# Copying the K projection out of PSUM on VectorE instead of ScalarE, in a fused FFN, linear attention and FFN kernel

## What was changed

The two copies of the K projection from PSUM (`pA2`) to `kbK` are issued by VectorE instead of ScalarE. On VectorE they stand after the copies of `u0fm` and before the sum phiQ. On ScalarE the Relu that makes `mxb` from `kbQ` now stands directly behind the exponential, and the wait for `kbK` behind it. The semaphores keep their counts.

```diff
@@ VectorE, first stage
                     v.tensor_copy(u0fm[:, t % 2, 512:1024], tpB[:, 4:8, :].rearrange("p a b -> p (a b)")).then_inc(sU0fm, 1)
+                v.wait_ge(tK, t + 1)
+                v.tensor_copy(kbK[:, 0:512], pA2[:, 0:512]).then_inc(vKbK, 1)
+                v.tensor_copy(kbK[:, 512:1024], pA2[:, 512:1024]).then_inc(vKbK, 1)
                 if t >= 2:
                     v.wait_ge(dQT, SET * (t - 1))
                 v.wait_ge(sEQ, t + 1)
@@ ScalarE, first stage
                 ssync(e, e.activation(mnb[:, :], kbQ[:, :], AF.Relu, scale=-1.0))
                 e.activation(eb[:, :], mnb[:, :], AF.Exp, scale=-1.0)
-                e.wait_ge(tK, t + 1)
-                e.copy(kbK[:, 0:512], pA2[:, 0:512]).then_inc(vKbK, 1)
-                e.copy(kbK[:, 512:1024], pA2[:, 512:1024]).then_inc(vKbK, 1)
+                e.activation(mxb[:, :], kbQ[:, :], AF.Relu).then_inc(sEQ, 1)
                 e.wait_ge(vKbK, 2 * t + 2)
-                e.activation(mxb[:, :], kbQ[:, :], AF.Relu).then_inc(sEQ, 1)
                 e.wait_ge(vPhiQ, t + 1)
```

## What the kernel has to compute

```python
def ffn(x, weight):
    return jnp.einsum('bsi,oi->bso', x, jnp.sign(weight))

def attn(x, Wq, bq, Wk, bk, Wv, bv, Wo, bo):
    Q, K, V = (split into heads of x @ W.T + b)
    Q, K = elu(Q) + 1, elu(K) + 1
    KV = jnp.einsum('bhnd,bhne->bhde', K, V)
    out = jnp.einsum('bhnd,bhde->bhne', Q, KV)
    norm = jnp.einsum('bhnd,bhd->bhn', Q, K.sum(axis=2))[..., None] + EPS
    return (out / norm, heads merged) @ Wo.T + bo

x = x + 0.5 * ffn(layernorm(x), weight)
x = x + attn(layernorm(x), ...)
x = x + 0.5 * ffn(layernorm(x), weight)
```

## Baseline

| | |
|---|---|
| time, median of 3 runs | 2083.32 us (2082.28 to 2083.71) |
| profiled execution, its own time | 2084.25 us |
| span of its slowest core | 2082.6 us |
| spans of all cores | 2074.6 to 2082.6 us |
| mean granted TensorE clock, all cores | 0.992 to 0.993 |
| TensorE matmul busy | 1771.0 us (85%) |
| ScalarE busy | 1241.8 us (60%) |
| VectorE busy | 763.0 us (37%) |
| busy between 400 and 700 us: TensorE, ScalarE, VectorE | 274.18, 216.97, 109.70 us of 300 |

### Its profile

The page is one execution under the profiler, slowest core; times in us unless marked ns, Lnnn a source line. Parts: engine busy times, 40 slices in busy tenths (PEclk is TensorE's granted clock), DMA queues, the critical chain, the costliest instruction groups (busy, mean ns, idle before and its releaser), DMA issues.

```text
span 2082.6 us, 33065 instructions; the slowest of 8 cores (2074.6 to 2082.6 us)
## 1 busy us (share of the span) xinstructions
PE 1771.0 (85%) x10784; PEld 794.9 (38%) x10784; DVE 763.0 (37%) x2049; ACT 1241.8 (60%) x2025; POOL 147.5 (7%) x274
## 2 busy tenths in 40 slices
PE   0499999999999999999999998788888888888887
PEld 0233333333333333333333333334444444444443
DVE  2143343333433433433433433134443443443443
ACT  1367767777677777676777677544444444444443
POOL 1000000000000001000000000001001011011010
PEclk9999999999999999999999999989999999999999
DMA  8622222222222223222222222123333333333332
GB/s 181 122 66 88 90 67 88 90 66 89 90 66 88 89 67 119 74 82 89 67 89 89 67 88 69 46 102 117 112 127 117 112 127 115 114 126 114 117 123 80
DMA packets 134630, 199.34 MB, mean 96 GB/s; under 512 B 88384, under 2 KB 88384, under 8 KB 134464
## 3 DMA queue, kind: packets, MB, share of 16 engines
q0 software_dynamic: 32960, 109.08, 15.7%
q1 hardware_dynamic: 101504, 88.15, 13.9%
HBM read 104.87 MB, written 83.89 MB: 91 GB/s over the span
## 4 chain that ended last, share of the span: by engine, by line
ACT 39%; PE 30%; issue 18%; DVE 8%; DMA 3%; ACTq 1%; DVEq 1%; SPq 0%
PE pA L465 23%; DVE y2t L343 4%; ACT u1b L444 4%; PE pA L470 3%; ACT mnb L407 3%; ACT mxb L405 3%; ACT mnb L399 3%; ACT mxb L409 3%; ACT vb L418 3%; ACT u2b L450 3%; ACT nb L359 3%; DVE phiQ L314 2%; ACT r L358 2%; ACT kbQ L387 2%; ACT eb L400 2%
## 5 line engine op out<-in xcount | busy, mean ns | idle before, releaser
L465 PE MATMUL pA<-sw,u2fm 128*128 128x512 bf16 x1024 | 231.3, 379 | 76.3 <-DVE y2t L343 75.5
L476 PE MATMUL pA<-wv,u1fm 128*128 128x512 bf16 x1024 | 242.4, 379 | 37.7 <-ACT kbK L402 37.7
L476 PE MATMUL pA<-wk,u1fm 128*128 128x512 bf16 x1024 | 242.4, 379 | 18.3 <-ACT kbQ L387 18.3
L444 ACT ACTIVATE u1b<-y2t 128x1024 bf16<-128x1024 f32 x64 | 67.7, 1057 | 300.3 <-DVE y2t L343 300.3
L465 PE MATMUL pA<-wo,attnfm 128*128 128x512 bf16 x1024 | 235.7, 384 | 4.3 <-ACT attnfm L433 0.9
L465 PE MATMUL pA<-sw,u0fm 128*128 128x512 bf16 x1024 | 237.2, 385 | 0.0
L465 PE MATMUL pA<-wq,u1fm 128*128 128x512 bf16 x1024 | 233.7, 382 | 0.0
L314 DVE TENSOR_TENSOR phiQ<-eb,mxb 128x1024 bf16<-128x1024 bf16 x64 | 44.3, 693 | 424.2 <-ACT mxb L405 424.2
L465 PEld LDWEIGHTS pA<-sw,u2fm 128*128 128x128 bf16 x1024 | 95.6, 97 | 191.8 <-issue 85.9
L476 PEld LDWEIGHTS pA<-wv,u1fm 128*128 128x128 bf16 x1024 | 90.4, 97 | 152.4 <-issue 61.6
L343 DVE SCALAR_TENSOR_TENSOR y2t<-pA,y1in 128x1024 f32<-128x1024 f32 x64 | 78.3, 1224 | 190.5 <-PE pA L470 190.5
(11 more groups left out here) (120 smaller groups left out, 2397.9 us busy)
## 6 DMA issues: line engine op xcount, KB each, us to landing
xt<-x SPq DMA_DIRECT2D x64, 512.0 KB, 3.9
y1scr<-y1t POOLq DMA_DIRECT2D x64, 512.0 KB, 3.9
y1in<-y1scr POOLq DMA_DIRECT2D x64, 512.0 KB, 3.6
out<-y3t SPq DMA_DIRECT2D x64, 512.0 KB, 2.6
qscr<-qfm POOLq DMA_DIRECT2D x64, 256.0 KB, 3.2
qfin<-qscr POOLq DMA_DIRECT2D x64, 256.0 KB, 3.9
qfm<-phiQ SPq DMA_TRANSPOSE x512, 2.3
stg<-wfT SPq DMA_DIRECT2D x4, 512.0 KB, 8.7
```

The source lines that it names most:

```text
L444: e.activation(u1b[:, 0, :], y2t[:, tw % 2, :], AF.Square, accum_out=sq3b[:, :]).then_inc(sSq3, 1)
L465: mm = e.matmul(dst[:, h*512:(h+1)*512], lhs_fm[:, c*P:(c+1)*P], w_sb[:, c, h*512:(h+1)*512], start=(c == 0), stop=(last and c == 7))
L476: mm = e.matmul(dst[:, h*512:(h+1)*512], lhs_fm[:, c*P:(c+1)*P], w_sb[:, c, h*512:(h+1)*512], start=(c == 0), stop=(last and c == 7))
```

## On the chip

New time over old: 0.9669, so faster.

| | before | after |
|---|---|---|
| time, median | 2084.62 us | 2015.52 us |
| ratio, 95% interval | | 0.9669 (0.9658 to 0.9681) |
| span of the slowest core | 2082.6 us | 2015.8 us |
| mean granted TensorE clock, all cores | 0.992 to 0.993 | 0.990 to 0.995 |
| start of the second stage's matmuls, slowest core | 1348.7 us | 1278.9 us |

The kernel became 3.3% faster. Both medians are over all runs, 4 of 10 before and 1 of 9 after being slow ones (2161.32 to 2320.57 us and 2246.76 us); the medians of the fast runs are 2083.31 and 2014.01 us, and the ratio is theirs. The first stage ends 69.8 us earlier; the second stage takes about what it took (701.4 and 703.4 us from the first to the last start of its first matmuls, those on `kvz_sb`).

What follows compares the result with a forecast made beforehand. First stage bound by TensorE, held up by ScalarE at two places in each of 64 iterations; 0.25 + 0.83 us, counted as 1.03, times 64 is 66 us, so 2083 less 66 gives 2017 us, between 2005 and 2036.

Steps and rivals of the forecast that it cites:

- TensorE stops at two places that ScalarE holds up: First stage, each iteration: TensorE waits at the V projection for kbK, and 0.83 us before the key-value matmuls for vb.
- V starts about 0.25 us earlier: V projection: VectorE's first kbK copy, about 0.6 us, ends near 613.05, so V starts near 613.2 instead of 613.43.
- ScalarE's chain gains 1.07 us, TensorE 0.83 of it: Relu of kbQ starts near 612.80 instead of 613.87, vb comes 1.07 us earlier; key-value matmuls gain at most 0.83 us.
- The sum 0.25 + 0.83 = 1.08 us: TensorE's gain per first-stage iteration: 0.25 us at V plus at most 0.83 us before the key-value matmuls.
- The discount from 1.08 to 1.03 us an iteration: First stage: nearly both gates close together, so 1.03 us an iteration was counted; times 64, 66 us.
- The second stage does not change: Second stage: no change in its time; the whole gain of 66 us comes from the first stage.
- The way to the other side, a lower granted clock with less idle time: TensorE clock 0.93 instead of 0.99 adds about 1.3 us to 18 us of matmuls; about 2100 us; chance of slower 0.03.

## Afterwards

### Why the prediction was right

The main cause of the gain is that vb, ScalarE's last product of an iteration, now comes before TensorE asks for it, while the copy that opens the V projection comes a little earlier too. TensorE's waits for vb fell from 56.6 to 2.6 us over the kernel and those for kbK from 37.7 to 25.6 us: 66.1 us together, of the 66.8 us by which the span of the slowest core fell. The forecast was 2017 us, and 2015.52 were measured, 0.9669 of before (0.9658 to 0.9681).

- **"TensorE stops at two places that ScalarE holds up": right.** (It also waits 0.27 us an iteration for kbQ, which the prediction left out and the change leaves as it is: 18.3 and 18.6 us in all.) Both places were loaded alone, starting from the kernel after. With one more copy of 0.60 us (start to start) in front of kbK on VectorE, the kernel took 2051.82 us, 36 more. With one more Relu, 0.95 us start to start, in front of vb on ScalarE, it took 2067.21 us, 52 more. In that kernel ScalarE was 72% busy in the first stage, as it was before the change (216.97 of 300 us), and yet the addition was paid nearly in full. Its longest idle time, 2.7 us an iteration, lies ahead of the kbQ copies, where it waits for the Q projection; between the K projection and vb it is idle only for the 0.89 us in which it waits for phiQ.
- **"V starts about 0.25 us earlier": 0.18 us.** From the end of K to the start of V it was 1.12 us and is 0.94. The prediction's own times give 0.23 (613.43 less 613.2). The copy was put at 0.6 us, half of an evacuation of 1024 elements in 1225 ns; it takes 692 ns, so half of the elements is more than half of the time. The Trainium skill ("VectorE: DVE Perf Modes", the section on the TRN2 errata) gives a copy out of PSUM a fixed part beside one cycle an element where nothing speeds it up: 120 cycles on VectorE at 0.96 GHz, 172 on ScalarE at 1.2 GHz. An estimate from that page for 512 elements is 0.66 us and 0.57 us. The trace has 692 ns on VectorE, 5% more, and 568 to 590 ns on ScalarE, which agrees. So the move put the copy on the slower engine of the two; V still gained, because VectorE starts the copy 0.10 us behind the end of K, where ScalarE started it 0.41 us behind.
- **"ScalarE's chain gains 1.07 us, TensorE 0.83 of it": 1.18 and 0.91.** From the end of K to the end of vb it was 9.72 us and is 8.54. The Relu starts 0.40 us behind K, not 0.49, and vb is ready 0.24 us before the key-value matmuls. The 0.83 us, called the most that TensorE could win there, was exceeded because the matmuls now start 0.08 us before the modelled end of the S projection. The sum 0.25 + 0.83 = 1.08 us came out because two errors of 0.07 and 0.08 us cancel in 0.18 + 0.91 = 1.09, and that is luck. The discount from 1.08 to 1.03 us an iteration, for two gates that close nearly together, was not needed: measured is 19.58 less 18.50, 1.08 us; over 64 iterations that is 69 us, and the first stage did end 69.8 us earlier.
- **"The second stage does not change": right**, to 2 us of 701, measured on two different cores.
- **The way to the other side, a lower granted clock with less idle time, did not come.** TensorE's busy time rose from 274 to 289 us in 300, and the clock granted in those windows was 1.00 before and after. (Its price was also put a little high: 18 us of matmuls at 0.93 in place of 0.99 take about 1.2 us more, not 1.3.)

What the forecast did not say is how much the two parts of the change need each other. With the copies moved and the Relu left behind them, the kernel took 2079.13 us (0.9965 of before, 0.9945 to 0.9985): V started as early as in the full change, and the wait for vb, 0.94 us in place of 0.83, took most of it back. With the Relu moved and the copies left on ScalarE, an iteration took 19.62 us on an undisturbed core against 19.58: the wait for vb was gone, and V started 0.93 us later. Neither part alone is worth more than some 7 us; together they are worth 69.

### What to carry to other kernels

When one engine feeds another at two places of a loop, list both waits with what ends them, and sum the change at each: a gain at the first is only kept as far as the second allows. Here ScalarE, 72% busy, held up TensorE through the order of its work, and taking two operations off it paid only because the next operation in its order could then run at once and did not wait for the same data. Time an added or removed operation from start to start, not by its length, and don't halve the time of a large one to get that of a small one.

### What the runs showed of the hardware

In one kernel a core lost its clock behind a pause of TensorE in nearly every second iteration. In the kernel with only the Relu moved forward, TensorE's pause ahead of V is 1.5 us in one piece, where the kernel before had 0.57 us there and 0.83 us ahead of the key-value matmuls. On core 1, in all four runs, the mean granted clock was 0.967 to 0.969 and the span about 50 us over that of the other cores. Its timeline, in two neighbouring iterations:

```profile
610.42 3.44 PE L476 MATMUL pA<-wv,u1fm 128*128 128x512 bf16 x8 [1.53 <-ACT kbK L403]
...
631.70 1.89 PE L476 MATMUL pA<-wv,u1fm 128*128 128x512 bf16 x8 [1.52 <-ACT kbK L403]
```

And the same core in stretches of 2 us, where PEclk, the granted clock, is the number behind the busy times:

```profile
608.00:610.00 2.00, 0.90 (x10) 0.50 (x9) 0.09 (x1) 2.00 (x3) 0.00 (x0) 1.00 0.00 0
610.00:612.00 2.00, 1.57 (x5) 0.63 (x6) 0.60 (x1) 1.83 (x3) 0.00 (x0) 0.65 0.04 9
612.00:614.00 2.00, 2.00 (x6) 0.51 (x4) 0.00 (x0) 1.94 (x3) 0.00 (x0) 0.50 0.11 23
614.00:616.00 2.00, 2.00 (x9) 0.70 (x8) 1.36 (x3) 1.67 (x5) 0.00 (x0) 1.00 0.14 33
...
632.00:634.00 2.00, 2.00 (x10) 0.71 (x9) 0.00 (x0) 1.76 (x3) 0.00 (x0) 1.00 0.08 16
```

Behind the first pause the clock fell to 0.50, which is 1.2 of 2.4 GHz, and eight matmuls took 3.44 us in place of 1.89; behind the second, as long a pause, it did not fall. From 400 to 1000 us core 1 was granted 0.96, core 3 of the same run 1.00 with the same pauses. The Trainium skill ("TensorE: Matmul & The Clock Gate", Part 1) says that the clock has these two rates and goes by how busy TensorE has been of late; the trace agrees on the rates.

The timelines of the other cores tie the falls to the pause. On core 1, 28 of the 64 first halves of V are slowed (2.34 to 3.54 us), each directly behind a wait for kbK of 1.52 us or more. This is all of the loss: a V matmul takes 430 ns there and 381 on core 3, which over 1024 of them is 50 us. In the profiled run it also happens once or twice in the first stage on each of cores 3 to 7, behind waits of 1.79 us or more. In the kernels before and after, whose waits for kbK are 0.9 us at most on the slowest core, no core shows a slowed row of seven or more projection matmuls from 100 to 1270 us; in the kernel before there is one on each core from 1319 to 1327 us, on core 7 directly after a wait for vb of 2.2 us. Why core 1 falls in nearly every second iteration and the others hardly ever stays open. It is not a slower core as such: with the copies moved and the Relu left behind them, on the same chip, it was granted 0.993 in the profiled run.

It is also why a time measured as that of the slowest core can't be read alone: 2133.73 us looks like a cost of the order, and seven cores of eight show next to none.
